# Pausing a fused attention and expert kernel two steps later, with projections moved and half of the output adds taken off VectorE

**Trace summary.** The page is one execution under the profiler, slowest core; times in us unless marked ns, Lnnn a source line. Parts: engine busy times, 40 slices in busy tenths (PEclk is TensorE's granted clock), DMA queues, the critical chain, the costliest instruction groups (busy, mean ns, idle before and its releaser), DMA issues.

```text
span 363.1 us, 10240 instructions
## 1 busy us (share of the span) xinstructions
PE 308.6 (85%) x3808; PEld 255.2 (70%) x3808; DVE 276.1 (76%) x587; ACT 202.4 (56%) x616; POOL 177.0 (49%) x169
## 2 busy tenths in 40 slices
PE   0882479889888885999999999999999899999970
PEld 0872146556556554999999999999999666665650
DVE  6867978999999997667759677686686388888860
ACT  3832124454445443676767767767677766666430
POOL 3510007777777772166666656666566538003020
PEclk9996566999999998799999999999999999999995
DMA  8999971111111114022222222222210099102010
GB/s 230 243 222 149 334 177 47 54 53 53 46 54 54 53 54 127 23 58 64 62 78 67 61 74 61 62 67 69 68 45 31 25 248 283 54 2 60 2 47 15
DMA packets 47489, 32.48 MB, mean 89 GB/s; under 512 B 3738, under 2 KB 44221, under 8 KB 47440
## 3 DMA queue, kind: packets, MB, share of 16 engines
q1 hardware_dynamic: 43120, 23.36, 27.9%
q0 software_dynamic: 4320, 8.47, 6.7%
HBM read 16.47 MB, written 15.80 MB: 89 GB/s over the span
## 4 chain that ended last, share of the span: by engine, by line
PE 51%; DVE 18%; POOL 17%; issue 8%; DMA 2%; SPq 1%; POOLq 0%; DVEq 0%
PE t_ps L524 18%; PE y_ps L533 18%; POOL slot_rows L347 17%; DVE sb_mx L862 5%; PE s_ps L441 5%; DVE sb_probs L866 5%; PE m_ps L516 2%; PE qk_ps L430 2%; PE v_ps L461 2%; PE y_ps L404 1%; DMA sb_gbias<-in_L_ffn_gate_b 1%; DVE sb_stats L635 1%; PE t_ps L398 1%; DVE sb_xnT L645 1%; DMA slot_rows<-sb_xn,sb_pos 1%
## 5 line engine op out<-in xcount | busy, mean ns | idle before, releaser
L368 POOL DMA_INDIRECT token_results<-sb_ys,sb_xs x71 | 85.3, 1202 | 65.0 <-ACT sb_ys L615 51.8
L608 ACT ACTIVATE sb_hT<-t_ps,sb_wl 128x128 f32<-128x128 f32 x284 | 81.0, 368 | 43.8 <-PE t_ps L524 42.5
L347 POOL DMA_INDIRECT slot_rows<-sb_xn,sb_pos x64 | 63.2, 987 | 55.4 <-DVE sb_late L798 35.2
L524 PE MATMUL t_ps<-sb_xsT,sb_wl 128*128 128x128 f32 x568 | 76.8, 279 | 0.0
L533 PE MATMUL y_ps<-sb_wl,sb_hT 128*128 128x128 f32 x568 | 76.0, 277 | 0.5 <-DVE sb_ys L915 0.5
L524 PEld LDWEIGHTS t_ps<-sb_xsT,sb_wl 128*128 128x128 f32 x568 | 70.7, 196 | 0.4
L533 PEld LDWEIGHTS y_ps<-sb_wl,sb_hT 128*128 128x128 f32 x568 | 70.0, 194 | 0.6 <-ACT sb_hT L608 0.6
L893 DVE COPY sb_wl<-sb_expert_weights 128x1156 f32 x71 | 54.5, 767 | 20.3 <-issue 20.3
L588 ACT COPY sb_vbd<-v_ps 64x64 f32<-64x64 f32 x128 | 26.4, 206 | 50.7 <-PE v_ps L461 48.8
L441 PE MATMUL s_ps<-sb_km,sb_rot 32*64 32x256 f32 x352 | 32.0, 434 | 19.3 <-DVE sb_probs L866 13.3
L862 DVE TENSOR_REDUCE sb_mx<-s_ps 128x16 f32<-128x1024 f32 x32 | 39.0, 1220 | 10.8 <-PE s_ps L441 10.8
(11 more groups left out here) (99 smaller groups left out, 377.6 us busy)
## 6 DMA issues: line engine op xcount, KB each, us to landing
slot_rows<-sb_zeros SPq DMA_DIRECT2D x1, 4680.0 KB, 28.9
sb_xs<-slot_rows SPq DMA_DIRECT2D x36, 130.0 KB, 2.3
sb_expert_weights<-in_L_ffn_w SPq DMA_DIRECT2D x1, 2048.0 KB, 33.1
sb_expert_weights<-in_L_ffn_w SPq DMA_DIRECT2D x8, 256.0 KB, 6.3
sb_xn<-token_results SPq DMA_DIRECT2D x3, 512.0 KB, 6.7
sb_expert_weights<-token_results SPq DMA_DIRECT2D x3, 512.0 KB, 8.4
out<-sb_acc SPq DMA_DIRECT2D x3, 512.0 KB, 4.3
sb_acc<-in_L_attn_x SPq DMA_DIRECT2D x3, 384.0 KB, 5.6
```

Of the source, the lines that this page charges most:

```text
L347: pool.indirect_dma_start(xg_dram, bass.IndirectOffsetOnAxis(ap=pos[:, k, t:t + 1], axis=0), xn[:, t, :], None).then_inc(scattered[h], 16)
L368: pool.indirect_dma_start(y_dram, bass.IndirectOffsetOnAxis(ap=xs[:, u, ICOL:ROW].bitcast(I32), axis=0), ys[:, w, :], None, bounds_check=T ...
L524: mm = pe.matmul(t_ps[:, FC * (m % 2) + f, :], wl[:, m % RING, f * P:(f + 1) * P], xsT[:, m % 2, :], start=True, stop=True)
L608: ins = act.activation(hT[:, m % 2, f, :], t_ps[:, FC * (m % 2) + f, :], ACT.Gelu, bias=wl[:, m % RING, W_B1 + f:W_B1 + f + 1])
```

**Starting point.**

| what | value |
|---|---|
| median of 3 runs | 365.13 us (364.6 to 365.6) |
| profiled execution, its own time | 364.86 us |
| its span in the trace | 363.1 us |
| TensorE / VectorE / ScalarE / GpSimd busy | 308.6 / 276.1 / 202.4 / 177.0 us |
| GpSimd's 64 row writes | first at 54.64 us, last at 137.69 us, 987 ns each |
| TensorE's granted clock | 0.74 from 20 to 40 us, 0.59 from 40 to 60, 1.00 from 60 to 140, 0.71 from 140 to 145, 0.61 from 145 to 150, 1.00 from 150 to 340 |
| second expert matmuls of a tile (8 instructions) | 1.91 us at 147.15, 1.06 us at 149.91 |
| TensorE busy from 160 to 280 us | 120.00 of 120 us |

**Task.**

```python
# x: 2 x 2048 x 128, 16 heads of 8, chunks of 64, 8 experts of 128 -> 512 -> 128
def reference(x, w_attn, w_proj, gate_w, gate_b, w1, b1, w2, b2):
    xn = layernorm(x)
    q, k, v = split(xn @ w_attn.T)                     # heads of 8
    q, k = rope(q), rope(k)                            # position within the chunk
    p = softmax(q @ k.T / sqrt(8))                     # within each chunk of 64
    attn = (p @ v) @ w_proj.T
    topv, topi = top_k(xn @ gate_w + gate_b, 2)
    routing = scatter(softmax(topv), topi)
    ffn = sum(routing[:, e] * (gelu(xn @ w1[e] + b1[e]) @ w2[e] + b2[e]) for e in range(8))
    return x + attn + ffn
```

**Patch.** The pause moves from behind step 18 to within steps 20 and 21: expert step 0 stands behind part 2 of step 20, expert steps 1 to 71 behind part 3, and the last two behind part 0 of step 21. TensorE projects queries and keys at the end of the odd step before instead of the start of the even step, makes the values ahead of the scores instead of between their two halves, and uses another buffer for the expert rows' transposes. One pair fewer is projected among the expert tiles (4 instead of 5). For tiles 0 to 15 ScalarE copies the output projection to memory, and GpSimd adds it at the end in two groups of 8 tiles; VectorE adds it for tiles 16 to 31 only. ScalarE runs a one-element gelu ahead of the expert tiles and a one-element exponential near their end. The declarations of the new semaphores are left out of the diff.

```diff
@@ -169,6 +169,8 @@
         hT = sb("hT", [P, 2, FC, P])
+        warm = sb("warm", [1, 2])
+        kept = sb("kept", [P, KEPT, C])
         ys = sb("ys", [P, RING, P])
@@ -233,10 +235,9 @@
                     attention(n, part, lambda s: 0 <= n - s < TILES)
+                    for k in expert_steps(n, part):
+                        experts(k, lambda s: 0 <= k - s < SLOT_TILES)
                 between(n)
-                if n == EXPERTS_BEHIND:
-                    for k in range(SLOT_TILES + EXPERTS_LAG):
-                        experts(k, lambda s: 0 <= k - s < SLOT_TILES)
@@ -375,7 +376,14 @@
                 pool.wait_ge(part_done, g + 1)
-                pool.wait_ge(acc_done, GROUPS[g + 1])
+                if g < KEPT_GROUPS:
+                    pool.wait_ge(o_kept, GROUPS[g + 1])
+                    pool.tensor_tensor(acc[:, ts, :], acc[:, ts, :], kept[:, ts, :], ALU.add).then_inc(kept_added, 1)
+                    pool.wait_ge(kept_added, g + 1)
+                else:
+                    pool.wait_ge(acc_done, GROUPS[g + 1] - KEPT)
                 pool.tensor_tensor(acc[:, ts, :], acc[:, ts, :], got[1][:, ts, :], ALU.add).then_inc(tile_done, 1)
@@ -446,19 +454,21 @@
                 if part == 0:
+                    if n == -2:
+                        project(0)
+                    if has(2):
+                        wait_from(pe, vbd_ready, n - 2)
+                        if n == EXPERTS_BEHIND + 1:
+                            pe.wait_ge(xsT_ready, SLOT_TILES)
+                        pe.matmul(v_ps[:, 0, :], xnT[:, (n - 2) * P:(n - 1) * P], wv[:, :], start=True, stop=True).then_inc(v_done, 1)
                     if has(1):
...
                         scores(n - 1, (0, 2)).then_inc(s_half, 1)
-                    if n % 2 == 0 and (n + 2) // 2 < LATE_PAIR:
-                        project((n + 2) // 2)
                 if part == 1:
-                    if has(2):
-                        wait_from(pe, vbd_ready, n - 2)
-                        pe.matmul(v_ps[:, 0, :], xnT[:, (n - 2) * P:(n - 1) * P], wv[:, :], start=True, stop=True).then_inc(v_done, 1)
                     if has(1):
@@ -467,6 +477,9 @@
                     wait_from(pe, pT_ready, n - 2)
+                    if n == EXPERTS_BEHIND + 1:
+                        pe.wait_ge(hT_ready, SLOT_TILES)
                     for s in range(8):
@@ -477,6 +490,9 @@
                         wait_from(pe, yT_ready, n - 3)
+                        if n == EXPERTS_BEHIND + 1:
+                            pe.wait_ge(biased, SLOT_TILES)
                         vbd_a = vbd[:, a, :, :].rearrange("p q w -> p (q w)")
@@ -495,13 +511,17 @@
                         pe.wait_ge(yT_ready, n - 3)
-                        wait_from(pe, acc_done, n - 4)
+                        wait_from(pe, o_kept, min(n - 4, KEPT))
+                        wait_from(pe, acc_done, n - 4 - KEPT)
                         pe.matmul(m_ps[:, 0, :], yT[:, n % 2, :], wp[:, :], start=True, stop=True).then_inc(o_done, 1)
+                    if n % 2 == 1 and (n + 3) // 2 < LATE_PAIR:
+                        project((n + 3) // 2)
...
-                    pe.wait_ge(acc_done, EXPERTS_BEHIND - 3)
+                    pe.wait_ge(vbd_ready, EXPERTS_BEHIND - 1)
                 if n == 1:
@@ -513,7 +533,7 @@
                     wait_from(pe, xsT_ready, n)
-                    pe.transpose(m_ps[:, 0, :], xs[:, n % XS_RING, 0:C], ident).then_inc(xsT_done, 1)
+                    pe.transpose(v_ps[:, 1, :], xs[:, n % XS_RING, 0:C], ident).then_inc(xsT_done, 1)
                 if has(1):
@@ -536,12 +556,6 @@
                     project(pair)
-                if n == SLOT_TILES + EXPERTS_LAG - 1:
-                    pe.wait_ge(xsT_ready, SLOT_TILES)
-                    pe.wait_ge(hT_ready, SLOT_TILES)
-                    pe.wait_ge(biased, SLOT_TILES)
             everything(attention, experts, route_counts)
@@ -597,8 +611,16 @@
                     mask_keys(pair, (0, 1))
+                if part == 3 and has(4) and n - 4 < KEPT:
+                    act.wait_ge(o_done, n - 3)
+                    act.copy(kept[:, n - 4, :], m_ps[:, 0, :]).then_inc(o_kept, 1)
             def experts(n, has):
+                if n == 0:
+                    act.activation(warm[:, 0:1], kc[0:1, K_ID:K_ID + 1], ACT.Gelu)
+                if n == SLOT_TILES + 1:
+                    act.activation(warm[:, 1:2], kc[0:1, K_ID:K_ID + 1], ACT.Exp)
                 if has(1):
@@ -872,7 +894,7 @@
                         dve.reciprocal(rsum[:, :], y_ps[:, 1, :]).then_inc(rsum_done, 1)
-                    if has(4):
+                    if has(4 + KEPT):
@@ -904,7 +926,7 @@
                     wait_from(dve, h_done, n - 1)
-                    dve.tensor_copy(xsT[:, n % 2, :], m_ps[:, 0, :]).then_inc(xsT_ready, 1)
+                    dve.tensor_copy(xsT[:, n % 2, :], v_ps[:, 1, :]).then_inc(xsT_ready, 1)
                 if has(-1):
@@ -934,13 +956,24 @@
 LAG, EXPERTS_LAG = 4, 3
-EXPERTS_BEHIND = 18
+EXPERTS_BEHIND = 20
...
+def expert_steps(n, part):
+    if (n, part) == (EXPERTS_BEHIND, 2):
+        return range(1)
+    if (n, part) == (EXPERTS_BEHIND, 3):
+        return range(1, SLOT_TILES + 1)
+    if (n, part) == (EXPERTS_BEHIND + 1, 0):
+        return range(SLOT_TILES + 1, SLOT_TILES + EXPERTS_LAG)
+    return range(0)
 def rope_step(k):
@@ -948,6 +981,8 @@
 GROUPS = (0, 8, 16, 24, 28, 30, TILES)
+KEPT = 16
+KEPT_GROUPS = 2
```

More of the change, by code:

```diff
@@ L209, in build @@
             sem("v_done"), sem("vbd_ready"), sem("s_done"), sem("max_done"), sem("sub_done"))
-        rsum_done = sem("rsum_done")
+        rsum_done, o_kept, kept_added = sem("rsum_done"), sem("o_kept"), sem("kept_added")
         t_done, pT_ready, y_done, yT_ready, o_done, acc_done = (
```

**Effect.** Change in run time: -4.6%.

The changed kernel takes 347.7 us (347.43 to 349.4, 4 runs) beside 364.89 us, a ratio of 0.9536 (95% interval 0.9502 to 0.957). The span falls from 363.1 to 346.1 us, by 17.0 us.

| stretch | before, us | after, us | difference |
|---|---|---|---|
| up to the second matmul of the second expert tile | 149.91 | 147.10 | -2.81 |
| from there to that of the last expert tile | 134.67 | 134.08 | -0.59 |
| from there to VectorE's first maximum behind the pause | 3.40 | 1.82 | -1.58 |
| from there to its last maximum: 13 steps of 4.37, then 11 of 4.10 | 56.77 | 45.07 | -11.70 |
| from there to the end of the span | 18.35 | 18.03 | -0.32 |

A forecast was written before the change was run, and what follows sets the result against it. VectorE paces attention before the pause, routing and row writes gate the pause, and VectorE and TensorE alternate waiting after it. Savings of 4 + 8.7 + 1 + 1.3, about 15 us, give 350 us, range 346 to 356 us.

The forecast's parts named there:

- Two steps fewer behind the pause: Attention after the pause: each step takes 4.37 us, scores to scores, so two steps fewer save 8.7 us.
- The start of the expert tiles, with one projection fewer among them: First expert tile 2 us earlier, 1 to 2 us from less low clock, 1 us from one projection fewer: 4 us.
- the row writes' earlier start: Routing stretch: without the projection's 1.70 us hold on VectorE, GpSimd's row writes start and end about 2 us earlier.
- The stay at the lower clock: TensorE in the first expert tiles: a shorter stay at the 1.2 GHz level gives back 1 to 2 us.
- Copies on ScalarE shorten VectorE's steps: Ahead of the pause: copies replace two adds of 0.23 us or less; with the earlier projection, two steps take about 9.6 us.
- Values out from between the halves of the scores: Attention after the pause: moving the values saves perhaps 0.1 us in each of 11 steps, 1 us.
- Scores started among the last expert tiles: Way out of the expert tiles: starting scores there takes 1 to 1.5 us off the 1.95 us wait.
- GpSimd's adds cost nothing: GpSimd's extra adds fall where it waits for attention and should cost nothing.
- The way to the other side: Split step 20 idles TensorE; some ten tiles at 1.2 GHz, each 1.9 us longer, end at 369 us; slower: 0.03.

**Why the sum held, and which of its steps did not.**

The main cause of the gain is a pair of parts: the pause two steps later and the projections at the end of the odd steps. Together, and with nothing else, they bring the kernel from 364.8 to 356.8 us; the later pause alone leaves it at 364.7 us. Undone one at a time in the changed kernel of 347.7 us, either one costs about 10 us: 357.3 us with the projections back, 358.1 us with the pause back.

The reason is that two chains meet at the first expert tile, GpSimd's row writes and the attention steps ahead of the pause. Before, the rows ended last and TensorE sat idle 3.31 us; two more steps at the old pace (10.6 us) overran that by far, and the steps then ended last. The earlier projection took VectorE's waits away (0.70 us in every second step, 1.70 us in the routing), and two steps took 9.80 us. With the later pause alone the second matmul of the second expert tile came at 159.57 us, 9.66 us later than before (149.91); with the projections moved as well at 152.52 us; in the changed kernel, which also enters the expert tiles better, at 147.10 us, earlier than before although two more steps stand ahead of it. Only then are two steps fewer behind the pause a gain: they are 8.7 us of the 17.0 us by which the span of the traced execution got shorter.

The pair alone stays 9.1 us short of the changed kernel. By the traces most of that lies in three places: the way from step 20's subtraction to the second expert tile's second matmul (10.93 instead of 7.30 us), the steps behind the pause (48.31 instead of 45.07 us from the first maximum to the last) and the way from the last expert matmul to the first maximum (3.41 instead of 1.82 us).

Step by step, the prediction:

- **Two steps fewer behind the pause, 8.7 us: right.** VectorE's maxima show 11 steps there instead of 13, and the old step was 4.37 us.
- **The start of the expert tiles, with one projection fewer among them, 4 us: about right in size, partly wrong in reason.** Up to the last expert tile 3.4 us are gained (2.81 and 0.59). It was put down to the row writes' earlier start, which did come (53.02 instead of 54.64 us). In the changed kernel the rows no longer end last, though: TensorE waits 1.38 us for them and transposes the first tile at 140.20 us, but VectorE's copy of it follows only at 141.61 us, behind step 20's subtraction and a copy of weights. What the earlier routing brought, it brought by starting the steps earlier: the first product with the cosines behind the routing came at 59.32 instead of 62.08 us, 2.76 us earlier. The stay at the lower clock was forecast to get shorter; it is gone, with a granted clock of 1.00 from 140 to 150 us.
- **Copies on ScalarE shorten VectorE's steps: wrong.** With all adds back on VectorE the kernel took 348.0 us, 0.3 us more, within the range of the changed kernel's runs. The add was counted as 0.23 us or less of each step. It stood between a reciprocal and the multiply that waits for its result, and that pair takes 0.98 us from start to start without the add and 1.01 us with it. The shorter steps are the projections' doing: two steps take 10.60 us with the projections back, 9.82 us with the adds back, and 9.82 us where the projections and the later pause are the only change. Over 14 steps ahead of the pause that made 5.5 us (68.84 instead of 74.33 us), where about 7 us was forecast for 15.
- **Values out from between the halves of the scores, 0.1 us a step: mis-sized.** It was 0.27 us, 4.10 instead of 4.37 us, and with the values put back the kernel took 351.2 us, 3.5 us more. TensorE had idled 0.23 us a step for VectorE's subtraction and then put the values between the two halves, where VectorE's maximum waited for them. Ahead of the scores they fill the idle time, and the maximum comes earlier: VectorE's wait for the scores fell from 0.68 to 0.41 us. The forecast named the loop, two engines that wait in turn, but no row stood behind its 0.1 us.
- **Scores started among the last expert tiles, 1 to 1.5 us: right, slightly small.** From the last expert matmul to the first maximum it takes 1.82 instead of 3.40 us, 1.58 us less. With the pause split it is 1.8 to 2.0 us in all five kernels, in one piece 3.4 us in all three. How much of it is the scores' earlier start and how much the early table load stays open, as neither was undone by itself.
- **GpSimd's adds cost nothing: right.** With these adds back on VectorE the kernel took 348.0 us, and from VectorE's last maximum to the end it was 18.02 us, beside 18.03 us with GpSimd's adds.
- **The way to the other side, a split step 20 that keeps TensorE at 1.2 GHz: the opposite happened.** With the split pause the granted clock stayed at 1.00 from 140 to 150 us. With the pause in one piece behind step 20 it fell to 0.50 from 145 to 150 us, and the way from step 20's subtraction to the second expert tile's second matmul took 10.9 us, in two kernels, instead of 7.3 us with the split, in four. The values' place is not the reason, as with the values put back it took 7.3 us too. But the split was not undone by itself in the changed kernel, and the kernels compared differ in the buffer of the transposes and the early table loads as well, so how much of these 3.6 us is the split's own stays open.

The sum was 15 us and the gain 17.2 us: the missing 2 us are the values' term (3.0 us in the trace instead of 1), and the other misses about cancel (3.4 us instead of 4 up to the last expert tile, 1.6 instead of 1.3 on the way out of them, 0.3 us behind the last maximum instead of nothing). That they cancel is partly luck. The steps shortened less than forecast, as the adds were no part of it (9.80 us for two, where 9.6 us was forecast), and the earlier routing, counted for the row writes alone, brought the steps forward by 2.76 us.

**What to carry to other kernels.**

Where a pause waits for a second chain, moving work across it pays only as far as that chain is the later one: read for each of the two chains when it arrives, and forecast the move and the shortening as a pair, since either alone may show nothing (364.7 us here, for a part worth 10 us in company). An instruction between a producer and the same engine's instruction that waits for it can be nearly free (0.03 us here for an add of 0.23 us): look at starts with and without it before moving it to another engine. And in a loop of two engines that wait in turn, put work that depends on neither into the time one of them waits, not between the pieces that the other waits for.

**What the runs showed of the hardware.**

VectorE started an add that does not need the reciprocal's result 0.87 us after the start of a reciprocal of 128 x 128, and the multiply that waits for that result 0.98 us after it; the add of 0.23 us put between moved the waiting one by 0.03 us, to 1.01 us. The Trainium skill, "VectorE: DVE Perf Modes", section "The DRAIN you can't avoid", reports a chain of copies that took no longer with a semaphore behind each than with one behind the last. No run here has the dependent pair without its semaphore; what the traces show is the 0.11 us between the follower that does not need the result and the one that does.

TensorE's granted clock fell to half, its 1.2 GHz level, behind short waits: in the kernel with the later pause in one piece and the earlier projections it idled 1.58 us and 1.75 us around one transpose, the granted clock was 0.50 from 145 to 150 us, and the matmuls behind took 1.93 us instead of 1.06 us for eight. Waits of 1.57 and 0.82 us on the way into the expert tiles, in the changed kernel with the projections put back, left it at 1.00; a transpose and eight matmuls lay between them. After a wait of 11.27 us, in the changed kernel with the pause back at step 18, it started at 0.50 at 139.94 us, and at 146.30 us eight matmuls took 1.06 us again. By the Trainium skill, "TensorE: Matmul & The Clock Gate", section "What's actually happening", the low clock is the resting state and activity releases it; the last of these rows agrees.
